# Filler products, a moved root, moved router products and halved table reads in a gated cross-attention and mixture-of-experts block

## The chip, the cores and the metric

The kernel runs on one core of a Trainium2 chip. The core has TensorE (PE in the profile; PEld is its load of the stationary operand), VectorE (DVE), ScalarE (ACT), GpSimd (POOL) and SyncE (SP). Each engine works off its own queue in the order in which it was written, and waits on semaphores for the others. Time is device time of one execution in microseconds (us); a change is judged by the median of several executions.

## The reference, cut to what matters

Two sequences of 512 rows of width 128 pass a cross-attention on 154 context rows (16 heads of 8 dims, causal), and then a layer of 8 experts of which each row takes two, with a capacity of 160 rows for each of a row's two choices. Both parts are added to the rows through a gate.

```python
Q, K, V = heads(layernorm(x) @ Wq.T), heads(ctx @ Wk.T), heads(ctx @ Wv.T)
scores = where(causal, Q @ K.T / sqrt(8), -inf)          # 16 heads, 512 x 154
x = x + tanh(g_xattn) * (softmax(scores) @ V) @ Wo.T
xt = layernorm(x)
topv, topi = top_k(softmax(xt @ Wr), 2)
topv = topv / sum(topv)
onehot = one_hot(topi, 8)
keep = (cumsum(onehot, axis=0) <= 160) * onehot
w = einsum('tk,tke->te', topv, keep)
h = gelu(einsum('td,edf->etf', xt, W1) + b1)              # 8 experts, 128 -> 512
y = einsum('etf,efd->etd', h, W2) + b2                    # 512 -> 128
x = x + tanh(g_ffn) * einsum('te,etd->td', w, y)
```

## The kernel before, in words

The order of every queue is written out by hand, one function for each engine; nothing is scheduled by a program. The 1024 rows are 8 tiles of 128; `blocks` are the two sequences, tiles 0 to 3 and 4 to 7.

**Start.** SP loads the rows (`X`) and the context (`CT`). DVE takes mean and variance (`statistics`), POOL the power -0.5 of the variance (`root`, semaphore `rstd_ready`), DVE scales the rows (`layernorm`, into `xn`). TensorE turns them (`turn_rows`, L761), ACT copies them out of the accumulators (`xnT`), TensorE multiplies by the query weights (`queries`, L754), ACT keeps the high part (`q_high`), DVE the low part (`low_queries`, L1385). POOL meanwhile writes constants, packing matrices and the keys laid out by head (`keys_for_max`, L450).

**Groups of heads.** Eight groups `g` of four heads follow (`NG`, four for each sequence). For the softmax's maximum TensorE writes full scores into one of two accumulators `turn` (`maxima`, L793) and DVE reduces them (L1198); the banks alternate, so that TensorE waits for DVE's reduction of the one before last. `shares` and `maxima_beside` spread the maxima of later groups over the pieces of a group. `pack` (L806, L812) packs queries and maxima, ACT copies them, `scores` (L825, L835) and ACT's exponentials follow, POOL masks (`later_keys`), `values` (L849, L857) add up in `av`. `fold_parts` and `normalise` finish pairs of groups (`FOLD`).

**Narrow products.** Three products with 8 columns belong to the router: "weights" (`router("weights")`, L931, L932, DVE's copy L1223, which needs `centre`, L1429) and the logits of the normalised rows of either sequence (`router(0)`, `router(1)`, L937, L940, DVE's `given`, L1229). `ROUTER` says behind which group each stands, `BESIDE` and `BEHIND` the steps `post(k, n)` after the attention: n = 0 turns the attention, 1 and 2 multiply by the output weights (L891, L899), 3 counts places.

**Choice.** `choose` and `choose_and_add` on DVE take the two largest logits (`largest`, `largest_at`), the residual (`add_attention`, L1239), its statistics, and places. POOL then writes each row to its place in a table in HBM, 16 indirect transfers (`send`, L529), 8 for a sequence; SP reads the table back by expert (`xs_in[e]`).

**Experts.** Experts 0 and 1 take their rows by products on chip (`gather_on_chip`, L1037), the others from the table (`gather`, L1063). For an expert TensorE does `up` (L1078), ACT the gelu, DVE splits it into high and low parts (`split_hidden`, L1487, L1488), TensorE does `down` (L1092) and `turn_results` (L1102), and DVE weights the result (`results_out`, L1474). POOL writes the results of the six experts 0 to 5 to a second table, three indirect transfers each (L558). The results of experts 6 and 7 are added through products with marks (`mark_tokens`, L1505; `pick_results`, L1128). At the end SP reads the second table (`choice_rows`), one transfer for each choice, DVE adds it to the rows (L1547), adds the products (L1553), and SP writes the output in four pieces.

`fill` (L872) is a product of constants into an accumulator that nothing reads.

## Time and profile before

| what | us |
|---|---|
| median of three executions | 153.27 |
| lowest and highest of them | 151.27, 154.25 |
| the profiled execution | 148.62 |
| its span, first to last instruction | 146.9 |
| busy: PE, DVE, POOL, ACT | 117.8, 106.4, 82.7, 69.4 |

The profiled execution took 148.62 us, 1.72 us more than its span, and is 4.65 us under the median of the three. Busy time is a sum over the span; which engine is waited for differs from stage to stage.

### The profile page before, as it was taken

The page shows a single profiled execution, that of the slowest core. Times are in us where ns is not written, and L with a number is a line of the kernel's source. Part 1 is how long each engine was busy: PE and PEld are TensorE (multiplying, and loading weights), DVE is VectorE, ACT ScalarE, POOL GpSimd, SP SyncE. Part 2 cuts the span into 40 slices and gives each one's busy share as a digit, 9 for nine tenths or more (in the row PEclk, how much of TensorE's full clock was granted, in tenths as well). Part 3 has the DMA queues.
Part 4 walks back from the last instruction along what each step waited for, and adds up shares of the span by engine and source line. Part 5 has one row for each costly group of instructions (what it writes and reads, how often), then busy time and mean ns, then how long its engine had stood idle before and what let it go on. Part 6 is the DMA issues. An engine that isn't in the chain of part 4 may idle for free.

```text
span 146.9 us, 2141 instructions
## 1 busy us (share of the span) xinstructions
PE 117.8 (80%) x676; PEld 81.8 (56%) x676; DVE 106.4 (72%) x259; ACT 69.4 (47%) x123; POOL 82.7 (56%) x126
## 2 busy tenths in 40 slices
PE   0339999897989997979969386987899999979950
PEld 0124664453545646665229245875689989857630
DVE  4695865849485646378953795788799999997382
ACT  4823577166261446165536565661485646621110
POOL 6689789999939111012477637881087167686000
PEclk9999999999999999999999999999999999999997
DMA  4999750004400000000089201104911001111525
GB/s 121 262 216 283 180 164 0 0 4 145 143 0 0 0 0 4 0 0 2 28 251 355 88 2 37 55 32 79 260 39 35 4 16 36 30 34 43 187 100 143
DMA packets 18730, 12.42 MB, mean 85 GB/s; under 512 B 2965, under 2 KB 16967, under 8 KB 18720
## 3 DMA queue, kind: packets, MB, share of 16 engines
q1 hardware_dynamic: 17344, 10.31, 25.8%
q0 software_dynamic: 1088, 1.86, 3.8%
q10 hardware_dynamic: 288, 0.13, 0.3%
q8 instruction: 5, 0.08, 0.2%
q14 instruction: 5, 0.04, 0.1%
HBM read 7.45 MB, written 5.06 MB: 85 GB/s over the span
## 4 chain that ended last, share of the span: by engine, by line
PE 34%; DVE 26%; issue 11%; DMA 11%; POOL 6%; ACT 4%; SPq 2%; another core or an unknown queue 2%; POOLq 1%; DVEq 0%; ACTq 0%
PE turn L793 7%; PE av L849 5%; DVE top L1198 4%; POOL slots L529 4%; PE turn L806 3%; PE av L857 3%; DMA xn_all<-results 3%; DMA X<-x 3%; DVE shared L1488 3%; PE turn L812 2%; DVE shared L1487 2%; PE sc L754 2%; DMA parts_all<-slots 2%; PE sc L825 2%; DMA results<-p,result_of 2%
## 5 line engine op out<-in xcount | busy, mean ns | idle before, releaser
L1198 DVE TENSOR_REDUCE top<-turn 128x3 fp32r<-128x462 f32 (+2 forms) x44 | 26.2, 606 | 14.1 <-PE turn L793 7.2
L558 POOL DMA_INDIRECT results<-p,result_of x18 | 19.4, 1077 | 15.9 <-DVE p L1474 11.4
L649 ACT ACTIVATE p_all<-sc 128x1024 f32<-128x1024 f32 x16 | 15.5, 1022 | 15.6 <-PE sc L825 15.6
L793 PE MATMUL turn<-shared,q_all 128*128 128x462 f32 (+2 forms) x44 | 20.9, 481 | 2.3 <-DVE top L1198 1.4
L529 POOL DMA_INDIRECT slots<-rows,slot_of x16 | 17.6, 1101 | 7.5 <-issue 5.1
L1078 PE MATMUL sc<-q_all,w_all 128*128 128x320 f32 x96 | 17.0, 319 | 1.8 <-issue 1.8
L706 ACT ACTIVATE late<-sc,B 128x320 f32<-128x320 f32 x32 | 15.0, 528 | 6.8 <-PE sc L1078 5.0
L520 POOL TENSOR_SCALAR_AFFINE_SELECT p_all<-p_all 128x512 f32<-128x512 f32 x8 | 5.1, 640 | 20.2 <-ACT p_all L649 20.2
L1078 PEld LDWEIGHTS sc<-q_all,w_all 128*128 128x128 f32 x96 | 14.2, 188 | 2.6 <-issue 2.4
L793 PEld LDWEIGHTS turn<-shared,q_all 128*128 128x128 f32 x44 | 8.6, 195 | 11.3 <-ACT q_pack_all L615 4.7
L1488 DVE TENSOR_TENSOR shared<-late,shared 128x640 fp32r<-128x640 f32 x16 | 13.2, 826 | 0.6
L1487 DVE CAST shared<-late 128x640 fp32r<-128x640 f32 x16 | 9.2, 575 | 1.0 <-ACT late L706 1.0
L849 PE MATMUL av<-p_all,late 128*32 128x512 f32 x64 | 8.5, 604 | 0.1
L428 POOL TENSOR_TENSOR rstd<-mean_var,half 128x4 f32<-128x4 f32 x4 | 4.4, 1101 | 4.8 <-DVE mean_var L1184 4.8
L450 POOL TENSOR_TENSOR shared<-kT_part,head_mask 128x1540 fp32r<-128x1540 f32 (+1 forms) x2 | 7.1, 3535 | 0.0
L615 ACT ACTIVATE q_pack_all<-turn 128x512 fp32r<-128x512 f32 x8 | 4.8, 600 | 4.7 <-PE turn L812 4.7
L857 PE MATMUL av<-p,late 128*128 128x384 f32 x16 | 6.8, 505 | 0.0
L806 PE MATMUL turn<-q_all,pack_q 128*128 128x512 f32 x16 | 6.1, 463 | 0.5
L748 PE MATMUL sc<-CT,WK 128*128 128x320 f32 x2 | 1.4, 822 | 5.7 <-DMA CT<-ctxT 5.7
L694 ACT ACTIVATE yT<-av,B 128x320 f32<-128x320 f32 x4 | 2.1, 528 | 8.0 <-PE av L1092 8.0
L633 ACT ACTIVATE late<-av 128x512 f32<-128x512 f32 x4 | 2.4, 597 | 6.8 <-PE av L857 6.8
L512 POOL TENSOR_TENSOR w_all<-W,w_all 128x512 fp32r<-128x512 f32 x4 | 5.2, 1288 | 0.3
(216 smaller groups left out, 268.8 us busy)
## 6 DMA issues: line engine op xcount, KB each, us to landing
W<-w SPq DMA_DIRECT2D x8, 256.0 KB, 3.1
p_all<-w SPq DMA_DIRECT2D x8, 256.0 KB
slots<-slot SPq DMA_DIRECT2D x1, 1386.0 KB, 9.6
parts_all<-slots SPq DMA_DIRECT2D x6, 198.0 KB, 2.9
results<-zeros SPq DMA_DIRECT2D x2, 512.0 KB, 8.8
xn_all<-results SPq DMA_DIRECT2D x2, 512.0 KB, 4.0
X<-x SPq DMA_DIRECT2D x2, 256.0 KB, 3.5
out<-X SPq DMA_DIRECT2D x4, 128.0 KB, 2.0
```

The lines of the kernel that those rows point to most:

```text
L529: nc.gpsimd.indirect_dma_start(out=slots, out_offset=bass.IndirectOffsetOnAxis(ap=slot_of[:, c:c + 1], axis=0), in_=rows[:, t, :], in_offs ...
L558: nc.gpsimd.indirect_dma_start(out=results, out_offset=bass.IndirectOffsetOnAxis(ap=result_of[0:m, e, n:n + 1], axis=0), in_=y[0:m, e % 2, ...
L649: act.activation(p0[:, t, heads, :], sc[:, heads, :], ACT.Exp, scale=SCALE).then_inc(sc_free, 1)
L706: act.activation(hT[:, e % 2, c, :], sc[:, c, 0:SLOTS], ACT.Gelu, bias=B1[:, e, c:c + 1]).then_inc(h_ready, 1)
L793: mm = pe.matmul(o, qT[:, 0, b, qt * P:qt * P + P], kTr[:, b, h0:h0 + nh, 0:keys], start=True, stop=(qt >= 2), skip_group_check=True)
L806: pe.matmul(ps, pack_q[:, part, i].rearrange("p j s d -> p (j s d)"), qT[:, part, b, :], start=(part == 0), stop=False, skip_group_check=True)
L849: pe.matmul(av[32 * j:32 * j + VW, :], v0[:, b].rearrange("p h d -> p (h d)")[:, at:at + VW], p0[:, g % 2, j, :], start=(g % 2 == 0), stop ...
L857: pe.matmul(av[:, P:S], v1[:, b].rearrange("p i j d -> p (i j d)")[:, at:at + 4 * VW], p1[:, g % 2, :], start=False, stop=True, skip_group ...
L1078: mm = pe.matmul(sc[:, c, 0:SLOTS], w1_part[:, e, wp, c * P:c * P + P], xsT[:, e % 2, xp, :], start=(wp == xp == 0), stop=(wp == 1))
L1198: dve.tensor_reduce(top[:, qt, h0:h0 + nh, 3 * HD], ps[:, 0:nh * keys].rearrange("p (h k) -> p h k", h=nh), AX.X, ALU.max).then_inc(turn_f ...
L1487: step(dve.tensor_copy(hT_part[:, t, 0, c:c + 2, 0:SLOTS], h))
L1488: dve.tensor_tensor(hT_part[:, t, 1, c:c + 2, 0:SLOTS], h, hT_part[:, t, 0, c:c + 2, 0:SLOTS], ALU.subtract).then_inc(h_split, 1)
```

## The change

On TensorE: three products of zeros ahead of everything (L768 of the changed file), 12 and 4 fillers around the first `turn_rows`, 3 ahead of `post(0, 0)`, four products that add zeros to `av` ahead of `post(0, 2)`, 4 ahead of the last fold, 4 in place of 3 ahead of `post(1, 0)`, 4 ahead of `post(1, 1)`, 4 ahead of `up(0)`. `gather_on_chip` takes all high parts before the low parts. Expert 3's `gather` moves from ahead of `up(2)` to behind its first quarter. The router's products move from behind groups 2, 3 and 5 to behind groups 0, 1 and 2, and `std` and `centre` from DVE's group 1 to the start. `largest_at(1)` moves ahead of the second residual. On POOL the second `root` moves ahead of the eighth `send`, and the iota for the marks to group 4. On DVE the order of the expert loop is written out anew. The second table is read in four pieces, two from SP's queue and two from ACT's.

```diff
-        ROUTER = {2: "weights", 3: 0, 5: 1}
+        ROUTER = {0: "weights", 1: 0, 2: 1}
...
-                sp.dma_start(choice_rows[:, k], res_d[:, k]).then_inc(choice_in[k], 16)
+                sp.dma_start(choice_rows[:, k, 0:QT], res_d[:, k, 0:QT]).then_inc(choice_in[k][0], 16)
...
+                if g == SPLIT_FIRST:
+                    pool.wait_ge(pool_step, steps[0])
+                    pool.iota(token_row, pattern=[[1, NT], [NT, P]], base=0, channel_multiplier=0,
+                              allow_small_or_imprecise_dtypes=True).then_inc(token_ready, 1)
...
-            for t in range(QT):
+            for t in range(QT - 1):
                 send(0, t)
+            send(0, QT - 1, range(TOPK - 1))
             root(blocks[1], 4)
+            send(0, QT - 1, range(TOPK - 1, TOPK))
...
+            for n in range(2):
+                act.wait_ge(back[n], 16 * ST * STORED // 2)
+            for k in range(TOPK):
+                act.dma_start(choice_rows[:, k, QT:NT], res_d[:, k, QT:NT]).then_inc(choice_in[k][1], 16)
...
+            def add_zeros(ps, n):
+
+                for _ in range(n):
+                    pe.matmul(ps.rearrange("p (n d) -> p n d", n=2), identb[:, :],
+                              zeros[:, :].bitcast(BF16).unsqueeze(1).to_broadcast([P, 2, 2 * P]), start=False,
+                              stop=False, skip_group_check=True)
+
+            pe.wait_ge(zero_ready, 1)
+            for n in (4, 4, 2):
+                pe.matmul(sc[:, 3, 0:n * P].rearrange("p (n d) -> p n d", n=n), zeros[:, :],
+                          zeros[:, :].unsqueeze(1).to_broadcast([P, n, P]), start=True, stop=True,
+                          skip_group_check=True)
...
+            pe.wait_ge(consts2, 1)
+            fill(sc[:, 3, :], 12)
             turn_rows(0)
+            fill(sc[:, 3, :], 4)
             queries(0)
...
+                if g == NG + 1:
+                    pe.wait_ge(sc_free, 3 * NG)
+                    fill(sc[:, 0, :], 4)
...
+                if g == 5:
+                    fill(av[:, :], 3)
+                if g == 6:
+                    add_zeros(av[:, :], 4)
...
-            fill(sc[:, 0, :], 3)
+            fill(sc[:, 0, :], 4)
             post(1, 0)
+            fill(sc[:, 0, :], 4)
             post(1, 1)
...
                 row_logits(k)
                 step(largest(k))
+                largest_at(k)
                 add_attention(k)
                 dve.wait_ge(turn_free, uses[0])
                 statistics(blocks[k], x1)
-                step(largest_at(k))
...
             layernorm((QT, NT), X, xn, xn_ready)
+
+            dve.tensor_tensor(std[:, :], mean_var[:, :, 1], rstd[:, :], ALU.mult)
+            dve.wait_ge(consts1, 1)
+            dve.tensor_scalar(centre[:, :], identf[:, :], -1.0 / D, None, ALU.add).then_inc(centre_ready, 1)
+            dve.wait_ge(centre_ready, 1)
...
-            for k in range(TOPK):
-                dve.wait_ge(choice_in[k], 16)
-                step(dve.tensor_tensor(fin[:, :, :], fin[:, :, :], choice_rows[:, k], ALU.add))
+            for h in range(2):
+                tiles = slice(QT * h, QT * h + QT)
+                for k in range(TOPK):
+                    dve.wait_ge(choice_in[k][h], 16)
+                    step(dve.tensor_tensor(fin[:, tiles, :], fin[:, tiles, :], choice_rows[:, k, tiles], ALU.add))
```

TensorE's queue up to the first product for the maxima. `sc<-mask_q,identb` is a filler, `sc<-identf,xn_all` the turned rows, `sc<-xn_all,WQ` the queries. Before:

```order
L748 MATMUL sc<-CT,WK 128x320
L761 MATMUL sc<-identf,xn_all 128x128 x4
L754 MATMUL sc<-xn_all,WQ 128x512
L777 MATMUL sc<-kT_part,q_pack_all 128x320 x2
L793 MATMUL turn<-shared,q_all 128x512
```

And in the changed kernel:

```order
L768 MATMUL sc<-zeros 128x512 x2
L768 MATMUL sc<-zeros 128x256
L773 MATMUL sc<-CT,WK 128x320
L756 MATMUL sc<-mask_q,identb 128x512 x12
L786 MATMUL sc<-identf,xn_all 128x128 x4
L756 MATMUL sc<-mask_q,identb 128x512 x4
L779 MATMUL sc<-xn_all,WQ 128x512
L805 MATMUL sc<-kT_part,q_pack_all 128x320 x2
L821 MATMUL turn<-shared,q_all 128x512
```

Three products stand ahead of the keys' product, 12 behind it, and 4 between the turned rows and the queries.

DVE's queue at the start, from the keys by head to the first reductions of maxima (`top<-turn`). Before:

```order
L1377 TENSOR_TENSOR shared<-kT_part,head_mask 128x924
L1191 TENSOR_SCALAR xn_all<-X,mean_var,rstd 128x128 x4
L1385 TENSOR_TENSOR q_all<-sc,q_all 128x512
L1198 TENSOR_REDUCE top<-turn 128x4
L1198 TENSOR_REDUCE top<-turn 128x3 x6
```

And in the changed kernel:

```order
L1407 TENSOR_TENSOR shared<-kT_part,head_mask 128x924
L1221 TENSOR_SCALAR xn_all<-X,mean_var,rstd 128x128 x4
L1413 TENSOR_TENSOR std<-mean_var,rstd 128x8
L1415 TENSOR_SCALAR centre<-identf 128x128
L1421 TENSOR_TENSOR q_all<-sc,q_all 128x512
L1228 TENSOR_REDUCE top<-turn 128x4
L1228 TENSOR_REDUCE top<-turn 128x3 x6
```

`std` and `centre`, which stood between reductions of group 1, now stand ahead of the low part of the queries.

DVE's queue between the hidden parts of expert 5 and of expert 6 (`shared<-late` splits them, `w1_all<-W1,parts_all` are marks, `q_all<-turn1` low parts of expert 7's rows, `p1<-sc1` the results of expert 4). Before:

```order
L1488 TENSOR_TENSOR shared<-late,shared 128x640
L1505 TENSOR_SCALAR w1_all<-W1,parts_all 128x1024 x2
L1465 TENSOR_TENSOR q_all<-turn1,q_all 128x320
L1474 TENSOR_TENSOR p1<-sc1,slot_weight 128x384
L1487 CAST shared<-late 128x640
```

And in the changed kernel:

```order
L1519 TENSOR_TENSOR shared<-late,shared 128x640
L1505 TENSOR_TENSOR p1<-sc1,slot_weight 128x384
L1496 TENSOR_TENSOR q_all<-turn1,q_all 128x320
L1534 TENSOR_SCALAR w1_all<-W1,parts_all 128x1024 x2
L1518 CAST shared<-late 128x640
```

The results, for which POOL waits, stand ahead of the low parts and the marks.

## Rows read from the trace of the kernel before

**Rows 1.** The chain of waits in order of time, the start: start us, us, what.

```profile
9.13 1.10 PE sc L761 x4
...
10.90 2.09 PE sc L754 x2
13.02 0.61 ACT q_all L585
13.76 0.77 PE turn L793
...
15.08 0.70 DVE top L1198
```

**Rows 2.** TensorE in order of time, merged: start us, us, what, idle time before.

```profile
17.41 0.60 PE L761 MATMUL sc<-identf,xn_all 128*128 128x128 f32 x4
...
19.17 1.02 PE L754 MATMUL sc<-xn_all,WQ 128*128 128x512 f32 x2
...
85.00 3.61 PE L872 MATMUL sc<-mask_q,identb 128*128 128x512 bf16 x16
```

**Rows 3.** Busy time by stretch: stretch, length, busy by engine, granted clock, DMA.

```profile
8.00:15.00 7.00, 4.94 (x11) 2.54 (x11) 5.08 (x13) 1.72 (x3) 6.96 (x10) 1.00 1.15 246
```

**Rows 4.** DVE in order of time.

```profile
10.92 1.50 DVE L1191 TENSOR_SCALAR xn_all<-X,mean_var,rstd 128x128 f32<-128x128 f32 x4
13.64 0.69 DVE L1385 TENSOR_TENSOR q_all<-sc,q_all 128x512 fp32r<-128x512 f32 x1 [1.22 <-ACT q_all L585]
...
33.93 1.31 DVE L1429 TENSOR_SCALAR centre<-identf 128x128 f32<-128x128 f32 x1
```

**Rows 5.** POOL in order of time.

```profile
12.30 0.47 POOL L445 COPY CT<-CT 128x96 f32<-128x96 f32 x2
12.74 2.75 POOL L450 TENSOR_TENSOR shared<-kT_part,head_mask 128x1540 fp32r<-128x1540 f32 x1
...
19.47 0.20 POOL L477 MEMSET ones<- 128x128 bf16 x1 [0.18 <-POOL mask_k L475]
...
33.85 1.31 POOL L512 TENSOR_TENSOR w_all<-W,w_all 128x512 fp32r<-128x512 f32 x1
```

**Rows 6.** TensorE in order of time, at the router's products and the waits near them.

```profile
35.81 0.47 PE L793 MATMUL turn<-shared,q_all 128*128 128x462 f32 x1 [0.81 <-DVE top L1198]
...
39.98 0.33 PE L931 MATMUL turn<-identf,WO 128*128 128x128 f32 x1
...
47.36 1.03 PE L937 MATMUL turn<-wo_wr,xn_all 128*128 128x8 f32 x8
48.24 0.37 PE L940 MATMUL turn<-wo_wr 128*128 128x8 f32 x2
...
61.71 1.04 PE L937 MATMUL turn<-wo_wr,xn_all 128*128 128x8 f32 x8
...
64.57 1.13 PE L899 MATMUL turn<-WO,CT 128*128 128x128 f32 x8 [0.74 <-DVE given L1229]
```

**Rows 7.** The chain of waits around the second residual.

```profile
79.16 2.28 another core or an unknown queue
...
83.81 0.56 DVE best_at L1268 x4
```

**Rows 8.** The chain of waits at the end.

```profile
131.14 1.02 POOL results L558
...
136.74 4.51 DMA xn_all<-results
...
142.60 0.42 DVE X L1553
```

**Rows 9.** DVE in order of time, marks and results of experts 4 and 5.

```profile
123.67 1.46 DVE L1505 TENSOR_SCALAR w_all<-W,parts_all 128x1024 fp32r<-128x1024 f32 x2
...
125.45 0.54 DVE L1474 TENSOR_TENSOR p<-sc,slot_weight 128x384 f32<-128x384 f32 x1
...
129.10 0.55 DVE L1474 TENSOR_TENSOR p<-av,slot_weight 128x384 f32<-128x384 f32 x1
```

More of the change, by code:

```diff
@@ L285, in build @@
         padded, weights_ready, index_ready = sem("padded"), sem("weights_ready"), sem("index_ready")
-        choice_in = [sem(f"choice_in{k}") for k in range(TOPK)]
+        choice_in = [[sem(f"choice_in{k}{h}") for h in range(2)] for k in range(TOPK)]
         fin_ready, stored = sem("fin_ready"), sem("stored")
@@ L521, in later_keys, with send @@
                                    pattern=[[0, 4], [1, P]], channel_multiplier=-1).then_inc(masked, 1)
-            def send(k, t):
+            def send(k, t, choices=range(TOPK)):
                 pool.wait_ge(slot_ready, k + 1)
@@ L527, in send @@
                 pool.wait_ge(rows_ready, 1 if k == 0 else 2 + t - QT)
-                for c in range(TOPK * t, TOPK * t + TOPK):
+                for c in (TOPK * t + n for n in choices):
                     nc.gpsimd.indirect_dma_start(
@@ L743, in bank, with fill @@
                 return turn[n]
+            def fill(ps, n):
+                for _ in range(n):
+                    pe.matmul(ps, identb[:, :], mask_q[:, :, :].rearrange("p h k -> p (h k)"), start=True, stop=True,
+                              skip_group_check=True)
+            def add_zeros(ps, n):
+                for _ in range(n):
+                    pe.matmul(ps.rearrange("p (n d) -> p n d", n=2), identb[:, :],
[5 more added lines that the diff above has]
+                          zeros[:, :].unsqueeze(1).to_broadcast([P, n, P]), start=True, stop=True,
+                          skip_group_check=True)
             pe.wait_ge(ctx_in, 32)
@@ L867, in fold_parts @@
                 use_of["fold", pair] = full[0]
-            def fill(ps, n):
-                for _ in range(n):
-                    pe.matmul(ps, identb[:, :], mask_q[:, :, :].rearrange("p h k -> p (h k)"), start=True, stop=True,
-                              skip_group_check=True)
             def post(k, n):
@@ L1026, in gather_on_chip @@
                 ps = gathered(e)
-                if k == 0:
-                    pe.wait_ge(rows_split, 1)
                 pe.wait_ge(sel_ready, 1 if k == 0 else e + 2)
@@ L1032, in gather_on_chip @@
                     pe.wait_ge(oT_ready, NG // 2)
-                for t in range(*blocks[k]):
-                    if k:
-                        pe.wait_ge(rows_split, 2 + (t - QT) // 2)
-                    for part in range(2):
+                for part, ready in enumerate((rows_high, rows_split)):
+                    for t in range(*blocks[k]):
+                        pe.wait_ge(ready, 1 if k == 0 else 2 + (t - QT) // 2)
                         mm = pe.matmul(ps, rows_part[:, part, t, :], sel(e, t), start=(t == part == 0),
@@ L1064, in gather, with up @@
                 mm.then_inc(xsT_ps, 1)
-            def up(e, finished=None):
+            def up(e, finished=None, then_gather=None):
                 if e < SPLIT_FIRST:
@@ L1080, in up @@
                     mm.then_inc(h_ps, 1)
+                    if then_gather is not None and c == 0:
+                        gather(then_gather)
                     if finished is not None and c == FC - 2:
@@ L1106, in _ @@
             gather_on_chip(0, 1)
+            fill(sc[:, 3, :], 4)
             up(0)
@@ L1116, in _ @@
             for e in range(ON_CHIP, E):
-                if e + 1 < E:
+                if ON_CHIP < e < E - 1:
                     gather(e + 1)
-                up(e, e - 2 if e >= ON_CHIP + 2 else None)
+                up(e, e - 2 if e >= ON_CHIP + 2 else None, ON_CHIP + 1 if e == ON_CHIP else None)
                 if e > ON_CHIP:
@@ L1425, in _ @@
                     select_rows(0, slice(0, ON_CHIP))
-                if g == 1:
-                    dve.wait_ge(rstd_ready, 2)
-                    dve.tensor_tensor(std[:, :], mean_var[:, :, 1], rstd[:, :], ALU.mult)
-                    dve.tensor_scalar(centre[:, :], identf[:, :], -1.0 / D, None, ALU.add).then_inc(centre_ready, 1)
-                    dve.wait_ge(centre_ready, 1)
                 if g in ROUTER:
@@ L1498, in low_weights @@
                                   ALU.subtract).then_inc(w_late_split, 1)
-            PICKS = {4: [(E - 2, 0)], 5: [(E - 2, 1), (E - 2, 2)], 6: [(E - 1, 0)]}
             def mark_tokens(e, n):
```

52 lines of the change are left out of this document (30 added, 22 removed).

## The prediction

> **What bounds the kernel now.** I read the chain of waits first, then each engine in order of time around the places that the change touches, because the engine that is waited for differs from stage to stage. At the start the chain is serial [rows 1]: TensorE turns the rows, multiplies the queries, ACT keeps their high part, TensorE makes the first full scores, DVE reduces them. The reader should lay the same products beside each other: four turned tiles take 1.10 us at 9.13 and 0.60 at 17.41, the pair of query products 2.09 at 10.90 and 1.02 at 19.17 [rows 1, 2]. The granted clock prints 1.00 for the stretch from 8 to 15 us too [rows 3], but a factor of two in both pairs is what the two levels, 1.2 and 2.4 GHz, would give; I go by the durations and read the start as lying at the lower level. TensorE had idled until the rows came at 9.13 and then worked on and off.
>
> In the groups of heads TensorE is the bound, with waits for DVE of 0.8 and 0.7 where a router step or `centre` got in between [rows 6]. Around the second residual both engines wait for something the profile cannot name, 2.28 us [rows 7]. In the expert loop DVE hardly stops. At the end the chain runs through POOL's last transfers, the read of the second table, DVE's additions and the output [rows 8].
>
> **Part A, the start: -1.2.** Twelve fillers are to bring the clock up before the rows come. If that works, turned rows save 1.10 - 0.60 = 0.50 and queries 2.09 - 1.02 = 1.07, together 1.57: the high part of the queries ends at 13.63 - 1.57 = 12.06. Then DVE is late next. Its second layernorm ends at 10.92 + 1.50 = 12.42 [rows 4], and `std` and `centre` now stand behind it, ahead of the low part of the queries. `centre` took 1.31 while POOL's product of the same length ran beside it (33.93 to 35.24 against 33.85 to 35.16); a scaling of its shape in the layernorm takes 1.50 / 4 = 0.38 [rows 4, 5]. At its new place POOL runs two copies until 12.77 and then the keys' product of 2.75 [rows 5]. I take it that `centre` gets in between the copies and ends near 13.0; the low part (0.69) ends near 13.65 and the first reduction follows at once, against 15.08: -1.4. POOL's later constants, up to `ones` at 19.47 [rows 5], do not come earlier, and TensorE waits for them ahead of the groups: I give back 0.2.
>
> The cost of the fillers: the 12 take 12 x 0.226 = 2.7 us at the upper level, 3.61 / 16 each [rows 2], and up to twice that at the lower. Ahead of them the products of zeros are ten times 128 columns of f32; by the turned rows at the lower level (1.10 / 4 = 0.28 each) that is 2.8 us, and at twice that price 5.5, in a time in which TensorE has little else. The four behind the turned rows (0.9) lie beside ACT's copy. Best case of the part, no wait of `centre` and nothing given back: -1.9. Worst, `centre` behind all of POOL's product: 12.74 + 2.75 = 15.49, + 0.38 + 0.69 = 16.56 against 15.08, that is +1.5, less some 0.3 because the reductions behind the first then find their scores ready: +1.2.
>
> At this place the Trainium skill speaks against the change: "SBUF — State Buffer", section "Who interferes with whom", says that some DVE forms and GpSimd share a pair of ports under an exclusive lock that is held for a whole instruction, the order of issue deciding. The 1.31 of both engines agrees with it; by that rule a `centre` that is issued after POOL's product waits for all of it, which is the rival R1 below.
>
> **Part B, the groups: -1.1.** The weights' products cost TensorE 0.45 (0.33 and its pair) [rows 6] and DVE a copy of the like of 0.3, and now stand at the border of groups 0 and 1, where DVE is the bound: +0.5. `router(0)` costs 1.1 (47.36 to 48.24 + 0.37 - the overlap) and moves to group 1, where it stands in place of the 0.81 that TensorE waited behind `centre` [rows 6]; after group 1 the sum is about +0.65. Group 2 exchanges the weights' 0.45 and some idle time for `router(1)`, about even. Group 3 is rid of `router(0)`, -1.1. Group 5 is rid of `router(1)` (1.04 [rows 6], with the following product some 1.1) and of the 0.74 that TensorE waited for DVE's `given` ahead of the first output product; the four products that add zeros, 4 x 0.226 = 0.9, take up part of that: -0.7. 0.65 - 1.1 - 0.7 = -1.15, of which I take -1.1. Fillers ahead of a fold, of `post(1, 0)`, `post(1, 1)` and `up(0)` lie in waits for other engines; each block is 0.7 to 0.9 and would cost that much where its wait is gone. Bounds: 0, if DVE binds all groups and only moves the wait; -2.0, if the additions of zeros fit into what remains of the 0.74 and the 0.81 goes in full.
>
> **Part C, the choice: -0.4.** `largest_at(1)`, 0.56 [rows 7], goes into the wait ahead of the second residual. It saves at most 0.56 behind it; POOL's `root` waits for the variance anyway, so I count part. `root` ahead of the eighth `send` costs nothing that is waited for: the send (1.02 to 1.28, by [rows 8]) then fits ahead of the first of the second sequence. The iota leaves a place where it delayed only a cast of DVE. Bounds: 0 to -0.56; and -2.4 if the 2.28 goes with it (R3).
>
> **Part D, experts and end: -1.1.** DVE's total work is unchanged, but the results of expert 4 come ahead of three marks and the low parts: 3 x 0.73 + 0.43 = 2.6 [rows 9], the low parts by the length of the queries' (0.69 x 320 / 512), less some 0.5 of waiting for rows that are now asked for earlier: 126.0 becomes 123.9. Ahead of the results of expert 5 two marks fewer stand (-1.46), the same waiting given back: 129.65 becomes 128.6. POOL, which started expert 5's transfers at 131.14 [rows 8], then starts them near 129.5: -1.65. The last read (4.51) becomes four pieces on two queues. The bytes are the same; four half additions, of which two or three lie behind the last landing, stand in place of the whole ones: +0.5. That leaves -1.1. The other branch, the marks and products of experts 6 and 7, gets a mark more at its end and is not the later one; if it became so, the gain is gone. Bounds: -1.6 (the halves are free) and +0.7 (the four reads end 1.2 later than two, and the other branch keeps half of the 1.65).
>
> A second rule bears here. The pieces save nothing in the rows I have, since one read's 4.51 starts behind the last landing of POOL. The Trainium skill ("Trainium Kernel Development and Optimization", Key Constraints) says that transfers issued from SP's, ACT's and POOL's queues share 16 DMA engines and that several issuers save only the time of issue; no row here shows a read that is split so. By it the halves gain nothing, and D would stay at -1.1 or shrink to R4.
>
> **The sum.** -1.2 - 1.1 - 0.4 - 1.1 = -3.8. The profiled 148.62 becomes 144.8. The three runs had a median of 153.27, 4.65 above the profiled execution, and I carry that offset over unexplained: 149.5, or -2.5%. About 2% is what a measurement of this kernel can tell from no change, so the bounds are 150.2 and 156.3: the forecast lies just inside faster.
>
> **The rivals.** R1: `centre` waits behind the keys' product on POOL. For it: 1.31 for a 0.38 operation beside POOL, whose product began and ended within 0.16 of it [rows 4, 5]. Against: DVE comes at 12.5 and POOL's product begins at 12.74. A turns from -1.2 to +1.2: the sum is -1.4, 151.9.
>
> R2, slower than before: the fillers do not bring the clock up in time and stand in front of the rows. At the lower level the 12 take 12 x 0.45 = 5.4; if the products of zeros hold them up until 6.6, they end at 12.0, and the rows, ready at 9.13, are turned 2.9 late. With nothing of the 1.57 saved, A is +2.9 to +3.2 and the other parts -2.6: the sum is +0.3 to +0.6, 153.8. It decides from the point where the last filler ends after 11.7 (9.13 + 2.6). Against: TensorE has nearly all of the time before 9 us to itself.
>
> R3: the unnamed 2.28 ahead of the residual [rows 7] goes, because fillers keep TensorE at work there. For it: nothing named holds DVE in it. Against: fillers stood there before too. C becomes -2.4, the sum -5.8: 147.5.
>
> R4: the change does not do at the end what it says: POOL's transfers begin earlier, but the read in pieces, or the other branch, keeps the end where it was; D is +0.4. The sum is -2.3: 151.0.
>
> **How the numbers follow.** Forecast .50, with a spread of its own of 148.2 to 151; R1 .12, R2 .06, R3 .17, R4 .15. Faster by over 2%: R3 .17 and about .37 of the forecast and .02 of R4, together .56. Slower by over 2% needs R2 with fillers at the worst price and some more lost: .07 with what I have not thought of. The rest, .37, is within 2%. The range reaches to R3 on one side, with the spread of the offset (146.3), and to R1 on the other (152.3); R2 stays out.
>
> **What would show it.** In the profile after: A, turned rows at about 0.6 and queries at about 1.0 in place of 1.10 and 2.09, the first reduction near 13.65, `centre` at 0.4 and not 1.3 or behind 15.49; the last filler ended before 9.1. B, group 5's first output product without its 0.74, and some 1.1 won by then beyond the start. C, the residual at once behind its maxima, 0.56 not behind it; whether the 2.28 stays. D, results of expert 4 about 2 earlier against the loop's start, POOL's last chain 1.65 earlier, the read of four pieces no later than before. I am wrong if a wait of DVE takes the place of a clock that was won, or if the offset of 4.65 belongs to something that the fillers change, such as the clock at the start of the other executions.

## The result, and the profile after

Ten executions of the changed kernel have a median of 147.4 us (145.7 to 150.74), ten of the kernel before 150.77 (148.68 to 154.25); the ratio is 0.978 with a 95% interval of 0.971 to 0.985. A second set gave 0.9735 (0.966 to 0.981). The change makes the kernel 2.2 to 2.7% faster; that it is more than 2% is not settled, since the intervals end at 0.985 and 0.981. Executions well above the fastest of their kernel are left out of the ratios, here and below, but not out of the medians. Ahead of the result I had three executions of the kernel before, at 153.27; with ten it is 150.77, so 2.50 of the offset of 4.65 that I carried over was a matter of few executions.

The profiled execution took 146.21, its span is 144.5. Its mean granted clock is 0.971 (1 is the upper level all the time); in the profiled execution of the kernel before it is 0.993. The two profiles therefore do not differ by the change alone.

TensorE at the start, in order of time (start us, us, what, idle time before):

```profile
1.52 4.64 PE L768 MATMUL sc<-zeros 128*128 128x512 f32 x6 [1.52 <-POOL half L402]
...
6.71 2.75 PE L756 MATMUL sc<-mask_q,identb 128*128 128x512 bf16 x12
9.30 0.60 PE L786 MATMUL sc<-identf,xn_all 128*128 128x128 f32 x4
...
10.60 1.11 PE L779 MATMUL sc<-xn_all,WQ 128*128 128x512 f32 x2
...
19.68 0.50 PE L821 MATMUL turn<-shared,q_all 128*128 128x512 f32 x1 [0.42 <-POOL ones L477]
```

DVE at the same place:

```profile
7.83 1.11 DVE L1221 TENSOR_SCALAR xn_all<-X,mean_var,rstd 128x128 f32<-128x128 f32 x4
...
12.29 0.29 DVE L1415 TENSOR_SCALAR centre<-identf 128x128 f32<-128x128 f32 x1
12.62 0.69 DVE L1421 TENSOR_TENSOR q_all<-sc,q_all 128x512 fp32r<-128x512 f32 x1
13.31 3.81 DVE L1228 TENSOR_REDUCE top<-turn 128x4 fp32r<-128x512 f32 x6
```

The reader should lay these beside [rows 1, 4]: turned rows 0.60 in place of 1.10, queries 1.11 in place of 2.09, `centre` 0.29, the first reduction at 13.31 in place of 15.08. Two waits are new. The rows are ready at 8.94 (7.83 + 1.11), but the last filler lets them through only at 9.30, 0.36 later, where before the change it took 0.15 (8.98 to 9.13); and group 0 waits 0.42 for POOL's `ones`.

The ends of the groups on TensorE: the first sequence's output product (64.57 in [rows 6]), the second's.

```profile
62.03 1.05 PE L921 MATMUL turn<-WO,CT 128*128 128x128 f32 x8
...
76.05 1.14 PE L921 MATMUL turn<-WO,CT 128*128 128x128 f32 x8
```

The second residual on DVE; POOL's last send and first transfer of expert 5; the end of DVE:

```profile
79.20 0.75 DVE L1269 SCALAR_TENSOR_TENSOR X<-turn,gate,X 128x512 f32<-128x512 f32 x1 [1.63 <-remote]
```

```profile
94.86 0.97 POOL L529 DMA_INDIRECT slots<-rows,slot_of  x1 [0.30 <-issue]
...
127.64 1.07 POOL L561 DMA_INDIRECT results<-p,result_of  x1 [1.26 <-DVE p L1505]
```

```profile
136.50 2.86 DVE L1588 TENSOR_TENSOR X<-X,xn_all 128x512 f32<-128x512 f32 x4
140.19 1.65 DVE L1594 TENSOR_TENSOR X<-X,sc 128x256 f32<-128x256 f32 x4 [0.83 <-PE sc L1170]
```

The wait for a release that nothing names [rows 7] is still there. Expert 5's transfers begin 3.50 earlier (131.14 in [rows 8]), and the table's rows are all added at 139.36; but the end has moved only 2.41, because the additions of TensorE's products of experts 6 and 7 now wait 0.83 for these products. The chain of waits shows what held those (start us, us, what), and busy time by stretch the granted clock (the number ahead of the last two):

```profile
126.39 2.61 PE sc L1121 x6
...
130.51 2.79 PE av L1121 x12
```

```profile
28.00:34.00 6.00, 6.00 (x44) 3.93 (x40) 3.19 (x8) 2.81 (x4) 5.75 (x9) 1.00 0.05 9
...
99.00:102.00 3.00, 2.97 (x12) 2.08 (x10) 0.36 (x1) 0.96 (x2) 0.00 (x0) 0.51 0.90 193
128.00:132.00 4.00, 2.39 (x10) 2.39 (x11) 3.34 (x6) 0.55 (x2) 2.60 (x3) 0.66 0.13 41
```

In two stretches the clock was at its lower level, 1.2 GHz, which the profile before did not show ahead of its last 3 us.

Starts in us by the timelines of the profiled executions; the versions are those of the experiments. "Additions" is the end of the second table's last one.

| | before | changed | changed again | router back | router back, whole | start fillers on before |
|---|---|---|---|---|---|---|
| first reduction | 15.08 | 13.31 | 13.15 | 12.96 | 12.86 | 13.90 |
| first exponential, group 0 | 22.34 | 20.88 | 20.78 | 20.77 | 20.66 | 21.15 |
| first output product | 64.57 | 62.03 | 61.96 | 62.42 | 62.34 | 62.66 |
| output product, 2nd sequence | 78.32 | 76.05 | 75.99 | 76.16 | 76.10 | 77.80 |
| second residual | 81.54 | 79.20 | 79.14 | 79.31 | 79.24 | 80.98 |
| last send | 97.70 | 94.86 | 94.59 | 94.96 | 94.69 | 97.14 |
| expert 5's transfers | 131.14 | 127.64 | 128.84 | 127.00 | 129.02 | 131.85 |
| additions | 142.57 | 139.36 | 140.90 | 139.01 | 140.25 | 143.08 |

### The profile page after: what moved, and what is told of

Its sections match the earlier page's. It is cut to its first block, busy times and chain, and to the rows that moved or that the text cites. A ratio compares the mean times of both kernels' runs of the same rounds, so it can differ in the third digit from the quotient of the medians.

```text
span 144.5 us, 2233 instructions
## 1 busy us (share of the span) xinstructions
PE 128.4 (89%) x718; PEld 88.6 (61%) x718; DVE 105.1 (73%) x261; ACT 69.4 (48%) x123; POOL 81.4 (56%) x126
## 4 chain that ended last, share of the span: by engine, by line
PE 59%; POOL 12%; DVE 11%; issue 9%; ACT 3%; DMA 2%; POOLq 0%; DVEq 0%
PE sc L1105 10%; PE sc L1121 7%; PE av L1121 6%; PE turn L821 6%; PE av L877 4%; DVE top L1228 4%; POOL slots L529 4%; PE turn L834 3%; PE turn L1158 3%; PE av L885 3%; DMA X<-x 2%; PE sc L853 2%; PE turn L840 2%; PE turn L1090 2%; POOL shared L450 2%
## 5 line engine op out<-in xcount | busy, mean ns | idle before, releaser
L561 POOL DMA_INDIRECT results<-p,result_of x18 | 18.5, 1029 | 16.9 <-DVE p L1505 9.8
L821 PE MATMUL turn<-shared,q_all 128*128 128x462 f32 (+2 forms) x44 | 20.4, 467 | 1.9 <-DVE top L1228 0.6
L756 PE MATMUL sc<-mask_q,identb 128*128 128x512 bf16 x48 | 11.5, 379 | 0.0
L1518 DVE CAST shared<-late 128x640 fp32r<-128x640 f32 x16 | 8.2, 511 | 1.1 <-ACT late L709 1.1
L756 PEld LDWEIGHTS sc<-mask_q,identb 128*128 128x128 bf16 x48 | 4.5, 98 | 4.8 <-issue 0.6
L768 PE MATMUL sc<-zeros 128*128 128x512 f32 (+1 forms) x6 | 4.6, 946 | 1.5 <-POOL half L402 1.5
```

Source lines behind the costliest of these rows:

```text
L561: nc.gpsimd.indirect_dma_start(out=results, out_offset=bass.IndirectOffsetOnAxis(ap=result_of[0:m, e, n:n + 1], axis=0), in_=y[0:m, e % 2, ...
L756: pe.matmul(ps, identb[:, :], mask_q[:, :, :].rearrange("p h k -> p (h k)"), start=True, stop=True, skip_group_check=True)
L821: mm = pe.matmul(o, qT[:, 0, b, qt * P:qt * P + P], kTr[:, b, h0:h0 + nh, 0:keys], start=True, stop=(qt >= 2), skip_group_check=True)
```

## The experiments

My theory was the sum: a start at the upper clock, a router that stands better, choice and results earlier, halves that cost a little. The rivals: the gain is the start's alone; the ends are set by the clock and not by the order. Times are medians; each set has the kernel before beside it. The ratios hold the clock as well as the edit: the executions counted for router_late_centre_early had 0.959 to 0.977, those of the kernel before beside them 0.975 to 0.995. What a single edit does is therefore read from the stages of the profiles first.

| version | us | before | ratio (95%) | mean granted clock |
|---|---|---|---|---|
| no_start_fillers | 150.3 | 149.03 | 0.992 (0.985 to 1.000) | 0.968 |
| start_fillers_only | 148.05 | 149.03 | 0.987 (0.976 to 0.998) | 0.965 |
| router_back | 145.61 | 149.03 | 0.983 (0.974 to 0.993) | 0.986 |
| order_back | 149.12 | 149.03 | 0.995 (0.989 to 1.000) | 0.969 |
| changed_again | 145.97 | 150.06 | 0.974 (0.966 to 0.981) | 0.980 |
| start_fillers_on_before | 148.52 | 150.06 | 0.992 (0.985 to 0.998) | 0.970 |
| router_on_before | 149.39 | 150.06 | 0.986 (0.977 to 0.995) | 0.972 |
| router_back_whole | 146.03 | 150.06 | 0.974 (0.967 to 0.981) | 0.982 |
| choice_back | 148.11 | 151.47 | 0.993 (0.986 to 1.001) | 0.970 |
| router_late_centre_early | 149.77 | 151.47 | 1.002 (0.995 to 1.008) | 0.964 |
| fill_more | 147.27 | 151.47 | 0.981 (0.967 to 0.995) | 0.984 |
| eight_fillers | 148.86 | 150.2 | 0.994 (0.983 to 1.005) | 0.968 |

### no_start_fillers

```diff
-            pe.wait_ge(zero_ready, 1)
-            for n in (4, 4, 2):
...
-            fill(sc[:, 3, :], 12)
             turn_rows(0)
-            fill(sc[:, 3, :], 4)
```

> The changed kernel without the products of zeros and the 12 and 4 fillers around the first turned rows; all else as changed. My theory (part A is the clock at the start): turned rows take 1.1 again and the first query products 2.1, the first reduction of maxima comes at about 14.9 in place of 13.31, group 0's first full scores near 20.9 in place of 19.68, and 1.2 to 1.5 us are lost to the end. Rival (POOL's constants bind the start anyway, the gain ends there): at most 0.4 lost. Rival on the clock later on (the fillers' work is paid back by a lower granted clock in the experts): the granted clock of the runs is higher than that of the changed kernel, and the time is about even.

TensorE at the start of this version:

```profile
9.18 1.09 PE L781 MATMUL sc<-identf,xn_all 128*128 128x128 f32 x4 [1.97 <-DVE xn_all L1213]
10.96 2.07 PE L774 MATMUL sc<-xn_all,WQ 128*128 128x512 f32 x2 [0.69 <-ACT xn_all L584]
```

The first reduction came at 15.13, group 0's first exponential at 22.38, 1.50 later than with the fillers. That is part A as my theory had it; POOL's constants leave most of the gain. The granted clock was not higher without the fillers (0.968 against 0.975 in the changed kernel's first set), and the ratio rose from 0.978 to 0.992, so the rival on a clock that is paid back and a time about even falls.

### start_fillers_only

```diff
-                if g == NG + 1:
-                    pe.wait_ge(sc_free, 3 * NG)
-                    fill(sc[:, 0, :], 4)
...
-                if g == 5:
-                    fill(av[:, :], 3)
-                if g == 6:
-                    add_zeros(av[:, :], 4)
...
-            fill(sc[:, 0, :], 4)
+            fill(sc[:, 0, :], 3)
             post(1, 0)
-            fill(sc[:, 0, :], 4)
             post(1, 1)
...
-            fill(sc[:, 3, :], 4)
             up(0)
```

> The changed kernel with the start's fillers, but without the later ones (ahead of the first turned attention, the added zeros, ahead of the last fold, of the second sequence's maxima and of the first expert; 3 ahead of the second turned attention as before the change). If the later fillers hide in waits and do nothing, the time is within 0.5 us of the changed kernel and the stretches at half the clock in the experts stay. If they keep the clock up, it is slower by 1 us or more, with a lower granted clock behind 70 us. If they are what costs the clock in the experts, it is faster by 1 us or more and the granted clock is near 0.99.

Inconclusive. The ratio is 0.987, its interval overlaps that of the changed kernel, and the stretch of low clock around 100 us stayed (0.58 from 99 to 102). So that stretch does not need the later fillers. The profiled execution had one more, early, which the same code in the profiled execution of the changed kernel had not:

```profile
28.00:34.00 6.00, 6.00 (x25) 3.26 (x25) 2.12 (x4) 2.92 (x4) 5.75 (x8) 0.50 0.12 28
```

### router_back

```diff
-        ROUTER = {0: "weights", 1: 0, 2: 1}
+        ROUTER = {2: "weights", 3: 0, 5: 1}
...
-            dve.tensor_tensor(std[:, :], mean_var[:, :, 1], rstd[:, :], ALU.mult)
-            dve.wait_ge(consts1, 1)
-            dve.tensor_scalar(centre[:, :], identf[:, :], -1.0 / D, None, ALU.add).then_inc(centre_ready, 1)
...
+                if g == 1:
+                    dve.wait_ge(rstd_ready, 2)
...
```

> The changed kernel with the router's narrow products behind groups 2, 3 and 5 again, and std and centre in DVE's group 1. My sum (part B): the waits of 0.8 behind centre and of 0.7 behind the given logits come back, and 0.8 to 1.1 us are lost by the first output products (62.03 in the changed kernel), and as much at the end. Rival (DVE binds all groups): within 0.3 us there. At the start the low part of the queries comes 0.3 earlier, which POOL's constants swallow.

The rival was nearer. The first output product came at 62.42, 0.39 behind the changed kernel's, the second sequence's at 76.16, 0.11 behind. `centre`, back in group 1, did not cost its old 1.31 [rows 4]; DVE there:

```profile
32.38 0.69 DVE L1459 TENSOR_SCALAR centre<-identf 128x128 f32<-128x128 f32 x1
```

It now begins 1.55 earlier, beside POOL's masks and a cast; POOL's product of 1.31 [rows 5] is not beside it. It ends at 33.07, 0.08 behind the masks:

```profile
32.35 0.64 POOL L520 TENSOR_SCALAR_AFFINE_SELECT p_all<-p_all 128x512 f32<-128x512 f32 x1
```

TensorE's wait of 0.81 [rows 6] became 0.20:

```profile
33.64 0.48 PE L821 MATMUL turn<-shared,q_all 128*128 128x462 f32 x1 [0.20 <-DVE top L1228]
```

So most of this wait goes with the start's shift alone. No stretch of low clock lay ahead of the last 2 us of this execution, and it ended as my part D had it: additions at 139.01, and nothing waits for the products of experts 6 and 7. The ratio of 0.983, with an interval up to 0.993, takes in those of the changed kernel, so a cost in time is not shown.

```profile
136.87 2.14 DVE L1587 TENSOR_TENSOR X<-X,xn_all 128x512 f32<-128x512 f32 x3 [0.58 <-DMA xn_all<-results]
139.05 1.42 DVE L1593 TENSOR_TENSOR X<-X,sc 128x256 f32<-128x256 f32 x4
```

### order_back

```diff
-                if ON_CHIP < e < E - 1:
+                if e + 1 < E:
                     gather(e + 1)
...
-            low_rows(2)
-            results_and_weights(slice(0, 3))
...
+            for e in range(ON_CHIP, E):
+                if e + 1 < E:
+                    low_rows(e + 1)
...
```

> The changed kernel with DVE's order in the expert loop and the place of expert 3's rows as before the change; the table is still read in halves. My prediction's part D: POOL starts expert 5's transfers some 1.5 us later, and the end comes 1 us or more later. What the two traces suggest instead: the read of the table has some 1 us to spare behind the change, the products of experts 6 and 7 end last, so the end moves by less than 0.5 us, or even gets earlier since marks stand earlier again.

From the last send (97.84) to expert 5's transfers it took 35.98:

```profile
133.82 1.02 POOL L561 DMA_INDIRECT results<-p,result_of  x1 [0.30 <-issue]
```

In the changed kernel this stage took 32.78, in its second profile 34.25, in router_back 32.04, before 33.44. Executions without a low clock in the stage give 1.40 (33.44 - 32.04), those with one near 100 us 1.7 (35.98 - 34.25) and more. The first pair differs in more than DVE's order, in fillers among others. The order of DVE's loop is worth about what I had put down for the transfers, 1.65. The guess that it moves the end by less than 0.5 is refuted: the ratio rises to 0.995, with an interval above that of the changed kernel. The rise of 1.7% is 2.5 us and more than the transfers give; the lower clock of these executions (0.969) may hold the rest, which is not shown.

### changed_again

No edit.

> The changed kernel itself, once more, for a second profile and more times with their granted clock, beside the three others. If the stretches at half the clock belong to the kernel, its runs show a mean granted clock of about 0.975 again, where the version with the router's products in their old places showed 0.986 and the kernel before 0.979; and the time goes with the clock, about 1 us for each 0.012. If the stretches come by chance, neither holds. In stages without such a stretch every wait stands where the first profile has it, within 0.2 us.

Up to 80 us both profiles agree within 0.4. The low clock lay elsewhere: 0.51 from 83 to 86 us where the first had 1.00.

```profile
83.00:86.00 3.00, 3.00 (x8) 1.05 (x7) 2.86 (x9) 2.92 (x8) 1.95 (x2) 0.51 0.08 25
99.00:102.00 3.00, 3.00 (x15) 2.47 (x13) 2.03 (x3) 0.23 (x1) 0.00 (x0) 0.68 0.95 204
```

Where such a stretch falls changes from execution to execution, and the time follows: over both sets from 144.96 at a mean clock of 0.994 to 150.74 at 0.949. That is 1 us for each 0.008 of the clock, more than the 1 us for each 0.012 that I had expected. The mean was 0.980 here and 0.975 for the kernel before beside it, so the stretches do not belong to the changed kernel.

### start_fillers_on_before

```diff
+            fill(sc[:, 3, :], 12)
             turn_rows(0)
+            fill(sc[:, 3, :], 4)
             queries(0)
```

(and the products of zeros)

> The kernel before with the products of zeros and the 12 and 4 fillers around the first turned rows, and nothing else. By my part A: 1.2 us earlier by group 1 and as much after. By the trace with the router's products back in their old places: 1.6 earlier at group 1, and 2.1 to 2.2 from group 3 on, because centre then no longer runs beside POOL's product (0.7 in place of 1.31) and TensorE's wait of 0.81 goes too. The mean granted clock like that of the kernel before.

From the table: -1.19 at group 0's first exponential, -1.91 at the first output product. The second theory holds: the shift takes `centre` away from POOL's product (it takes 0.21), TensorE's wait behind it is gone, and 0.7 more is won. It would have been more, but the turned rows came at 9.88 here, 0.75 later than before, behind the fillers. At the second sequence's product only -0.52 is left, behind a stretch at 0.57 from 63 to 66 us. The time gained is 0.8%.

### router_on_before

The edit of router_back the other way round, on the kernel before.

> The kernel before with the router's narrow products behind groups 0, 1 and 2 and with std and centre at the start, and nothing else. By my part B: 1.1 us earlier at the first output products (64.57), less what centre costs at the start, where it stands ahead of the low part of the queries (0.3 to 0.5). By the rival theory (the moves win only the wait that centre caused, and the waits for DVE take the rest): 0.2 to 0.6 earlier there. If the narrow products among the first groups bring the lower clock, the profile has a stretch at half the clock between 27 and 36 us, the mean granted clock of the runs is below that of the kernel before by 0.01 or more, and the time is not better than before.

`centre` at the start cost nothing: it took 0.30 and ended before ACT's queries were there.

```profile
12.20 0.30 DVE L1385 TENSOR_SCALAR centre<-identf 128x128 f32<-128x128 f32 x1
13.58 0.69 DVE L1391 TENSOR_TENSOR q_all<-sc,q_all 128x512 fp32r<-128x512 f32 x1 [1.08 <-ACT q_all L585]
```

The profiled execution had a low clock from 28 to 34 us (0.59 as a mean), as expected from the narrow products; but the runs' mean clock of 0.972 is only 0.003 below that of the kernel before (0.975), and the time is better, so the rest of that expectation failed. Behind the low clock the first output product came at 65.38, 0.81 later than before, so the profile does not decide between the theories. Nor does the ratio of 0.986: it is 2.1 us, more than either theory gives, in an interval from 0.8 to 3.5 us. Over all profiles such a stretch near 28 us stands in four of seven executions of versions with the early router and in none of seven with the late one; one near 62 us, behind the late place of the last narrow product, stands in two of the seven late ones and in none of the early ones. That is a hint and not a proof.

### router_back_whole

```diff
-                sp.dma_start(choice_rows[:, k, 0:QT], res_d[:, k, 0:QT]).then_inc(choice_in[k][0], 16)
+                sp.dma_start(choice_rows[:, k], res_d[:, k]).then_inc(choice_in[k][0], 16)
...
-            for k in range(TOPK):
-                act.dma_start(choice_rows[:, k, QT:NT], res_d[:, k, QT:NT]).then_inc(choice_in[k][1], 16)
...
```

> The version with the router's products in their old places, and with the second table read in two whole transfers from one queue and added in two whole additions, as before the change. By my part D the halves cost 0.5 us behind the last landing, so this is 0.3 to 0.5 us faster than the version with halves: the additions end about 8.8 us behind the start of POOL's last transfer in place of 9.2. Rival (two queues and halves save time): slower by 0.5 us or more.

Its low stretches lie where those of changed_again lie, and POOL's last transfer started at 131.67 there and 131.69 here, so the ends can be laid side by side. Halves, in changed_again:

```profile
138.75 2.15 DVE L1588 TENSOR_TENSOR X<-X,xn_all 128x512 f32<-128x512 f32 x3 [0.62 <-DMA xn_all<-results]
```

Whole:

```profile
137.69 2.56 DVE L1581 TENSOR_TENSOR X<-X,xn_all 128x1024 f32<-128x1024 f32 x2 [1.23 <-DMA xn_all<-results]
```

140.90 against 140.25: halves on two queues cost 0.65. The Trainium skill ("Trainium Kernel Development and Optimization", Key Constraints) says that several issuers save only time of issue; the trace agrees, since the first addition began only 0.25 earlier (137.44 against 137.69).

### choice_back

```diff
-                largest_at(k)
                 add_attention(k)
                 dve.wait_ge(turn_free, uses[0])
                 statistics(blocks[k], x1)
+                step(largest_at(k))
...
-            for t in range(QT - 1):
+            for t in range(QT):
                 send(0, t)
-            send(0, QT - 1, range(TOPK - 1))
             root(blocks[1], 4)
-            send(0, QT - 1, range(TOPK - 1, TOPK))
```

> The changed kernel with the second root behind the eighth send and the second indices of the largest behind the statistics of the residual again. By my part C: the time from the second residual to POOL's last send of rows grows by 0.4 to 0.56 us (15.66 us in the changed kernel, 16.16 in the kernel before), and as much at the end. Rival (the indices and the power hide in other waits anyway): under 0.2.

From the second residual (79.31) to the last send (95.40) 16.09, against 15.66 in the changed kernel and 15.45 in its second profile: part C is 0.4 to 0.6 by the last send. That as much is lost at the end is not shown: the ratio of 0.993 is a loss of 1.5 to 2%, more than C, at a mean clock of 0.970.

### router_late_centre_early

router_back_whole with `std` and `centre` at the start.

> The changed kernel with the router's products behind groups 2, 3 and 5 again, but std and centre still at the start, and the second table read whole. If the gain that I gave to the router's move came from centre alone, TensorE's stages are those of the version with both moved back or up to 0.4 us earlier, and the first output products come within 0.4 us of the changed kernel's 62.03. The whole read ends 0.65 us earlier behind POOL's last transfer than the halves. If the early router's products bring the lower clock, there is no stretch at half the clock between 27 and 36 us here, and the mean granted clock of the runs is above 0.98.

Two misses. The turned rows came at 9.90, behind the fillers, group 0's first exponential 0.49 later than in router_back_whole (21.15 against 20.66), and so the first output product at 62.88. The mean clock of the runs was 0.964, not above 0.98, although no low stretch lay from 27 to 36 us. The whole read held: 8.61 from POOL's last transfer to the end of the additions, against 9.23 with halves. The profiles of fill_more and eight_fillers, with the same code up to there but for the number of fillers, answer the first question: their rows were turned at 9.16 and 8.89, and the first output product came at 62.25 and 62.18. That is between the 62.03 of the changed kernel and the 62.34 and 62.42 of the versions with both moved back, so the narrow products' place is worth some 0.2 there and that of `centre` some 0.1 to 0.2. The ratio, 1.002, suggests how much of the gain a clock can take: the code differs from router_back_whole (0.974) only in the place of two instructions of DVE.

### fill_more

```diff
+            fill(sc[:, 0, :], 8)
             post(1, 3)
...
+            pe.wait_ge(turn_free, full[0])
+            fill(turn[1][:, :], 4)
             turn_results(0)
```

> The version before this one with 8 more fillers ahead of the last count of places, where TensorE waits 2.2 us for the marks, and 4 ahead of the first turned results, where it waits for ScalarE. If waits of TensorE bring the stretches at half the clock around 83 and 100 us, they go, the granted clock of the runs rises towards 0.995 and the time falls by 1 us or more. If they come of too much work or by chance, the clock stays or falls and the time with it, by 0 to 1 us slower.

In the profile the clock is 1.00 around 83 and 100 us, and the mean clock of the runs is 0.984 against 0.964 in the version that it was made from; the ratio falls from 1.002 to 0.981. That does not show that waits of TensorE bring those stretches. The profile of the version that it was made from had 1.00 from 83 to 86 us too, those of the kernel before and of router_back had 1.00 at both places without these fillers, and half of the six runs were at 0.960 to 0.988 again. Besides, expert 5's results waited for a release that nothing names:

```profile
125.58 2.10 another core or an unknown queue
```

### eight_fillers

```diff
-            fill(sc[:, 3, :], 12)
+            fill(sc[:, 3, :], 8)
```

> The version with the router's products late, centre early and the table read whole, with 8 fillers in place of 12 ahead of the first turned rows. In the profiles so far the rows are ready at 8.9 us, the products of zeros take 3.9 to 4.6 us and the last filler lets the rows through between 8.8 and 9.9. If the fillers hold the rows up, the first turned rows come at 9.0 here even where the products of zeros take 4.6 us, 0.9 earlier than in the version with 12 (9.90), and the first reduction at 13.0 in place of 13.90; the time is 0.9 us below that version's at least. If the clock needs the last four, the turned rows or the query products take twice as long again (1.1 or 2.1 us) and the time is 1 us above.

TensorE:

```profile
6.36 1.89 PE L752 MATMUL sc<-mask_q,identb 128*128 128x512 bf16 x8
8.89 0.66 PE L782 MATMUL sc<-identf,xn_all 128*128 128x128 f32 x4 [0.64 <-DVE xn_all L1217]
```

TensorE waits 0.64 for the rows and the upper level stays, so in this execution the last four are not needed for the clock; the first reduction came at 13.12. But in this execution the fillers began at 6.36 and not at 7.01 as in order_back, and 12 would have held the rows up by some 0.05 (in fill_more they were turned 2.58 behind the first filler). The case that I wanted did not occur. The median is 0.9 below that of the version with 12, but in another set, and both ratios lie near 1, so a gain in the time is not shown. No version is shown to beat the changed kernel.

## Why the prediction was right, and where it was not

The direction held, and the number came out inside the range: 149.5 against 147.4, -2.5% against -2.2 and -2.7%. The size is in part luck. The profiled execution moved by 2.41 and not by 3.8, at a lower clock than the one before, and the medians by 3.37; the parts did not all come out, and 147.4 is the number that I had given R3 (147.5), which did not happen. My number was higher because I carried the offset over from three executions, 153.27, where ten have 150.77. A and C came out near their price, B as a sum, and D failed.

R1 did not happen (`centre` 0.29), but by little: `centre` ended at 12.58, and POOL's product began at 12.69.

```profile
12.69 2.76 POOL L450 TENSOR_TENSOR shared<-kT_part,head_mask 128x1540 fp32r<-128x1540 f32 x1
```

R3 did not happen either: the residual starts 3.15 behind the start of the second output product, before 3.22; its wait fell from 2.38 to 1.63 mostly because `largest_at(1)` (0.56) now stands in it. R2 came only in its beginnings: against the 0.15 before, the fillers hold the rows up by 0.2 here and by 0.8 in the profile of order_back (rows ready at 8.99, turned from 9.92).

**A, -1.2:** -1.46 at group 0's first exponential, -1.50 when undone. At the first reduction 1.77 was won for my 1.4, as `centre` was shorter than my 0.38; 0.31 of it went back by the exponential for my 0.2, where TensorE waits 0.42 for POOL's `ones`. The products of zeros took 4.64 for my 2.8, and so the last filler ended behind the rows.

**B, -1.1:** beyond the start's 1.46 it was -1.08 at the first output product and -0.81 at the second sequence's (-2.27 in all), and A with B gave -2.3 as forecast. But this step failed as a price of the router's move: undone, it costs 0.39 at the first output product and 0.11 at the second. I had counted the 0.81 behind `centre` as B's. It came from a coincidence, `centre` beside one product of POOL [rows 4, 5], and the shift of the start by 1.5 ended it: 1.31 became 0.69, and 0.21 in start_fillers_on_before. The Trainium skill ("SBUF — State Buffer", Who interferes with whom) has the two engines hold a shared pair of ports for a whole instruction; the trace agrees in that the long `centre` ended within 0.08 of POOL's product, and the one in router_back within 0.08 of POOL's masks. And the 0.74 ahead of the first output product is gone in router_back too, where the four added zeros stand in its place. Nor do B's own terms add up as written: 0.5 + 1.1 - 0.81 is 0.8 and not 0.65, and -1.1 - 0.74 + 0.9 is -0.9 and not -0.7; with them B is -1.2.

**C, -0.4:** -0.50 from residual to last send.

**D, -1.1:** this step failed. By the spans, the time from the last send to the end grew by 0.4 (-2.84 and -2.4) and in the second profile by 1.4 (-3.11 and -1.7); only router_back, with no low clock in this stage, took 0.9 less (-2.74 and -3.6). The terms missed as follows. Expert 5's transfers moved against the last send by -0.66 in the first profile and +0.81 in the second for my -1.65. In router_back they moved by -1.40, so the order was priced nearly right, and the sum lacks a term for the clock that falls in this stage. The halves cost 0.65 for my 0.5. And my sentence that the branch of experts 6 and 7 is not the later one was wrong. Its last products, before, in the changed kernel and in router_back:

```profile
141.09 0.63 PE L1140 MATMUL sc<-identf,late 128*128 128x128 f32 x4 [0.34 <-ACT late L724]
140.43 0.63 PE L1170 MATMUL sc<-identf,late 128*128 128x128 f32 x4 [0.34 <-ACT late L731]
138.44 0.63 PE L1170 MATMUL sc<-identf,late 128*128 128x128 f32 x4 [0.34 <-ACT late L731]
```

They end at 141.72, 141.06 and 139.07, the second table's additions at 142.57, 139.36 and 139.01: the branch had 0.85 to spare, and has none now, even where the clock does not fall. In the changed kernel's first profile it ended last by far: twelve of its products took 2.79 at a granted 0.50, where they took 1.88 at 1.00 in the second profile, and the six ahead of them 2.61 for 1.94, at a printed 1.00 in both.

## What to carry to other kernels

Price a wait as a coincidence when it comes from two engines that happen to meet: another edit ahead of it may end it, and then it is counted twice. Fillers that raise a clock must end before the work that they are for is ready, and they may run slowly themselves at first: behind the products of zeros the keys' product took 1.27 us in four of the profiles and 0.70 to 0.93 in the other seven that have them. Two profiles are best compared in stages in which both show the same granted clock. When a branch is made earlier, price the next one too, at the worst clock that the rows show.

## What was not expected

The clock of a single core fell in the middle of busy stages, in other places from one execution to the next; from 21 to 27 us TensorE had worked 5.22 of 6 us in the profiled execution of start_fillers_only, and from 28 to 34 the grant was 0.50. Most of the spread of a kernel's times goes with it: in the first set the kernel before took 147.17 to 147.57 at 0.983 to 0.995 in its five fastest executions and 152.57 to 153.93 at 0.958 and 0.959 in its four slowest. What makes the clock fall stays open.

TensorE can also be late with the clock printed at 1.00. By the chain of waits, the second six of a product took 2.61 at 126.39 where the first six took 1.11, ahead of the recorded fall (in the second profile the second six took 1.94):

```profile
125.21 1.11 PE sc L1121 x6
```

```profile
125.00:129.00 4.00, 2.27 (x12) 1.78 (x12) 3.93 (x8) 0.81 (x2) 2.15 (x3) 1.00 0.05 17
```

The second residual starts 3.14 to 3.34 us behind the start of the output product ahead of it in twelve of the fourteen profiles, with 1.00 printed. In the other two, start_fillers_only and router_on_before, the grant was 0.50 there, the product took 2.06, and the residual followed within 0.1 of its end, 2.10 and 2.16 behind its start. What delays the release in the twelve stays open.
